# A layer of attention and quantized FFN on eight cores: weight tiles quantized in pairs, norms by four tasks, more buffers, and held-back first value products

**Profiler page.** The page is one execution under the profiler, slowest core; times in us unless marked ns, Lnnn a source line. Parts: engine busy times, 40 slices in busy tenths (PEclk is TensorE's granted clock), DMA queues, the critical chain, the costliest instruction groups (busy, mean ns, idle before and its releaser), DMA issues.

```text
span 2249.5 us, 40380 instructions; the slowest of 8 cores (2224.6 to 2249.5 us)
## 1 busy us (share of the span) xinstructions
PE 1785.5 (79%) x10516; PEld 684.3 (30%) x10688; DVE 1379.8 (61%) x2112; ACT 1373.6 (61%) x1507; POOL 881.0 (39%) x728
## 2 busy tenths in 40 slices
PE   5788688898899877678878888787676666659998
PEld 2344233333333322222222222222222222224443
DVE  6556766666577667766666677655665644524444
ACT  3334377777677766658767877688777666640010
POOL 3665423256576556335444444334344410000000
PEclk9899899999999998889989999899899879779999
DMA  5445234464455475856565655555988899953564
GB/s 150 114 115 143 83 98 125 123 166 117 119 151 149 122 148 146 184 122 167 134 159 153 172 149 146 158 132 152 219 222 182 207 242 218 229 140 89 194 236 159
DMA packets 273981, 350.59 MB, mean 156 GB/s; under 512 B 115168, under 2 KB 192992, under 8 KB 271584
## 3 DMA queue, kind: packets, MB, share of 16 engines
q1 hardware_dynamic: 248624, 336.42, 57.5%
q10 hardware_dynamic: 25136, 11.58, 2.8%
HBM read 198.74 MB, written 136.45 MB: 149 GB/s over the span
## 4 chain that ended last, share of the span: by engine, by line
PE 37%; DVE 19%; DMA 11%; issue 11%; ACT 9%; SPq 6%; POOL 4%; ACTq 1%; DVEq 1%; POOLq 0%
PE JJ L804 10%; PE SC L1228 7%; ACT arena L880 7%; PE OO L788 6%; PE JJ L423 5%; PE SC L765 4%; DMA arena<-ug_scr 3%; DVE arena L956 2%; DMA arena<-arena 2%; DVE arena L354 2%; DMA t_scr<-arena 2%; DMA rr_scr<-rc 2%; SPq L453 2%; SPq L524 2%; DVE arena L370 2%
## 5 line engine op out<-in xcount | busy, mean ns | idle before, releaser
L880 ACT ACTIVATE arena<-SC,nbias 128x1024 bf16<-128x1024 f32 x1024 | 1084.5, 1123 | 314.3 <-PE SC L767 180.5
L788 PE MATMUL OO<-arena 64*128 64x512 bf16 x4096 | 644.6, 397 | 55.6 <-DVE arena L896 51.6
L765 PE MATMUL SC<-arena 64*128 64x512 bf16 x1024 | 405.7, 399 | 193.6 <-ACT arena L880 179.1
L767 PE MATMUL SC<-arena 64*128 64x512 bf16 x1024 | 410.7, 403 | 0.0
L804 PE MATMUL JJ<-arena 128*128 128x512 bf16 x1453 | 377.4, 392 | 13.4 <-issue 8.0
L423 PE MATMUL JJ<-arena 128*128 128x512 bf16 x715 | 205.8, 417 | 116.2 <-DVE nst L500 66.3
L788 PEld LDWEIGHTS OO<-arena 64*128 64x128 bf16 x4096 | 197.3, 97 | 256.3 <-issue 171.9
L765 PEld LDWEIGHTS SC<-arena 64*128 64x128 bf16 x1024 | 97.5, 96 | 530.7 <-issue 491.2
L443 POOL TENSOR_TENSOR arena<-arena 128x512 bf16<-128x512 bf16 x96 | 106.0, 1104 | 355.8 <-ACT arena L435 347.3
L461 POOL TENSOR_TENSOR arena<-arena 128x512 bf16<-128x512 bf16 x96 | 119.6, 1246 | 209.2 <-DMA arena<-arena 197.6
L804 PEld LDWEIGHTS JJ<-arena 128*128 128x128 bf16 x1536 | 128.9, 99 | 237.8 <-issue 128.8
(11 more groups left out here) (107 smaller groups left out, 1970.8 us busy)
## 6 DMA issues: line engine op xcount, KB each, us to landing
ug_scr<-arena SPq DMA_DIRECT2D x192, 256.0 KB, 4.5
arena<-ug_scr SPq DMA_DIRECT2D x96, 512.0 KB, 7.8
t_scr<-arena SPq DMA_DIRECT2D x96, 512.0 KB, 8.4
arena<-wug SPq DMA_DIRECT2D x48, 512.0 KB, 5.5
arena<-t_scr SPq DMA_DIRECT2D x48, 512.0 KB, 9.4
arena<-t_scr SPq DMA_DIRECT2D x16, 1536.0 KB, 8.0
arena<-arena SPq DMA_DIRECT2D x384, 32.0 KB, 2.4
v_scr<-arena SPq DMA_DIRECT2D x64, 192.0 KB, 2.4
```

The lines of the kernel that those rows point to most:

```text
L765: PE.matmul(sc[:, 0:512], kk[0:64, hd, s * 128:(s + 1) * 128], qd[0:64, :], start=True, stop=True, tile_position=(0, 0))
L767: PE.matmul(sc[:, 512:1024], kk[64:128, hd, s * 128:(s + 1) * 128], qd[64:128, :], start=True, stop=True, tile_position=(64, 0)).then_inc( ...
L788: mm = PE.matmul(acc, vt[r:r + 64, ch, 64 * hd:64 * hd + 128], pt[r:r + 64, u * 512:(u + 1) * 512], start=(s == 0 and u == 0), stop=(s == ...
L880: AC.activation(P[n % 3], SC[n % 2], AF.Exp, bias=nbias[:, h % 4:h % 4 + 1], scale=0.125).then_inc(a_exp, 1)
```

**Old kernel.**

| what | us |
|---|---|
| median of 2 runs | 2240.71 (2237.56 to 2243.86) |
| the profiled execution, its time | 2250.55 |
| its span, slowest core (fastest core) | 2249.5 (2224.6) |
| busy PE, DVE, ACT, POOL | 1785.5, 1379.8, 1373.6, 881.0 |

**Reference program.**

```python
xn = layernorm(x)
q, k, v = xn @ Wq.T + bq, xn @ Wk.T + bk, xn @ Wv.T + bv     # 16 heads
q, k = rope(q), rope(k)
s = softmax(q @ k.T / 8) @ v ;  s = s @ Wo.T + bo
# FFN: qdq = scale by max|.|/32767 over the whole tensor, round, scale back
f = qdq(xn)
up, gate = qdq(f @ wq4(w_up).T), qdq(f @ wq4(w_gate).T)      # wq4: 4 bits, blocks of 32
o = qdq(qdq(gate * round16(sigmoid(gate))) * up)
y = x + s * silu(o @ wq4(w_down).T)
```

**Patch.** Weight tiles go in pairs: VectorE takes the maxima of both tiles (two pieces, two steps apart), one set of small operations makes the scales of both, and the two roundings follow as pieces of their own, so one block of eight operations becomes five pieces over eight steps. WI has two buffers and WB three. Four tasks, now 8 steps apart in three groups a pair of heads, share one norm; a projection waits for the copy of the task before it. P has five buffers; the first value products of a block start one step later, at step 16b+3, and catch up two a step. TO and rc have three buffers, and the division's steps lie further apart. Room for this comes from the rotary tables, two of which stay in SBUF (each reloaded for its task group) in place of eight, and the product with the sine table is written over KX.

```diff
-    return (r // 12 + 1) * 128 + 2 + 10 * (r % 12)
+    u = r % 12
+    return (r // 12 + 1) * 128 + 2 + 42 * (u // 4) + 8 * (u % 4)
-RC_AT, REC_AT, RR_AT, RB_AT, OB_AT, OS_AT = 24, 28, 31, 35, 39, 42
+RC_AT, REC_AT, RR_AT, RB_AT, OB_AT, OS_AT = 24, 30, 33, 38, 44, 47
+def v_step(n):
+    b, j = divmod(n, 16)
+    return max(n + 1, 16 * b + 3 + j // 2) if b else n + 1
...
     def sp_tab_load(g):
+        if g >= 2:
+            SY.wait_ge(p_t2, tasks_to(g - 2))
+            SY.wait_ge(p_t1, tasks_to(g - 2))
...
     def pe_proj(q, half):
-                PE.wait_ge(d_nr, q)
+                PE.wait_ge(a_kb, q)
+                if q % 4 == 0:
+                    PE.wait_ge(d_nr, q // 4)
...
-    def pe_norm(q):
-        PE.wait_ge(p_sq, q + 1)
+    def pe_norm(u):
+        PE.wait_ge(p_sq, 4 * u + 4)
...
-            if n >= 18 and (n - 2) % 16 == 0:
-                values(n - 2)
-            if n >= 1 and (n < 16 or (n - 1) % 16 != 0):
-                values(n - 1)
+            for m in VALUES_AT.get(n, ()):
+                values(m)
...
-                if n >= 3:
-                    AC.wait_ge(pe_pv, n - 2)
+                if n >= NPB:                     # NPB = 5
+                    AC.wait_ge(pe_pv, n - NPB + 1)
...
-            b, r = divmod(n - 17, 16)
-            if r == 0 and 0 <= b < NBLK:
+            for b in block_at(n, 18):
                 block_out(b)
...
-            for k in w_at(n):
-                dv_w(k)
+            for d in (0, 2):
+                if n - d in STEP_W:
+                    dv_w_max(2 * STEP_W[n - d] + d // 2)
+            if n - 4 in STEP_W:
+                dv_w_scales(STEP_W[n - 4])
+            for d in (6, 8):
+                if n - d in STEP_W:
+                    dv_w_round(2 * STEP_W[n - d] + (d - 6) // 2)
```

More of the change, by code:

```diff
@@ L48, with tasks_to @@
 NTASK = len(TASKS)
+NTAB = 8 + 6 * 8
+def tasks_to(g):
+    return sum(1 for t in TASKS if t[3] <= g)
 def q_tasks_to(p):
@@ L63, in task_step, with norm_step @@
     r = q - NFT
-    return (r // 12 + 1) * 128 + 2 + 10 * (r % 12)
+    u = r % 12
+    return (r // 12 + 1) * 128 + 2 + 42 * (u // 4) + 8 * (u % 4)
 STEP_TASK = dict((task_step(q), q) for q in range(NFT, NTASK))
+def norm_step(u):
+    return task_step(4 * u + 3) + 8
+STEP_NORM = dict((norm_step(u), u) for u in range(NFT // 4, NTASK // 4))
 def ug_step(j):
@@ L98, with wl_step @@
 STEP_PB = dict((pb_step(t), t) for t in range(NP))
[L101 to L118, removed]
-RC_AT, REC_AT, RR_AT, RB_AT, OB_AT, OS_AT = 24, 28, 31, 35, 39, 42
+NPB = 5
+NWB = 3
+W_LEAD, W_APART = 18, 15
+W_ORDER = [0, 1] + [w for _, w in sorted([(ug_step(4 * w), w) for w in range(2, 48)]
+                                         + [(24 + 24 * v, 48 + v) for v in range(24)])]
+WPOS = dict((w, k) for k, w in enumerate(W_ORDER))
+W_PAIR = [0] + [min(ug_step(4 * w) - W_LEAD if w < 48 else NSTEP for w in W_ORDER[2 * m:2 * m + 2])
+                for m in range(1, 36)]
+for m_ in range(34, 0, -1):
+    W_PAIR[m_] = min(W_PAIR[m_], W_PAIR[m_ + 1] - W_APART)
+def wl_step(k):
+    return W_PAIR[k // 2 - 1] + 9 + k % 2 if k >= 4 else 0
+WC = [0, 0]
+for k_ in range(2, 72):
+    w_ = W_ORDER[k_]
+    s_ = W_PAIR[k_ // 2] + 8 + 2 * (k_ % 2)
+    WC.append(max(WC[-1], s_, ug_step(4 * (w_ - NWB) + 3) + 3 if NWB <= w_ < 48 else 0))
+STEP_W = dict((W_PAIR[m], m) for m in range(1, 36))
+STEP_WC = {}
+for k_ in range(2, 72):
+    STEP_WC.setdefault(WC[k_], []).append(k_)
+STEP_WL = {}
+for k_ in range(2, 72):
+    STEP_WL.setdefault(wl_step(k_), []).append(k_)
+RC_AT, REC_AT, RR_AT, RB_AT, OB_AT, OS_AT = 24, 30, 33, 38, 44, 47
 def block_at(n, lag):
@@ L131, in ob_step @@
     return 16 * b + OB_AT
+def v_step(n):
+    b, j = divmod(n, 16)
+    return max(n + 1, 16 * b + 3 + j // 2) if b else n + 1
+VALUES_AT = {}
+for n_ in range(NSTEP):
+    VALUES_AT.setdefault(v_step(n_), []).append(n_)
 def ev_slot(j):
@@ L191, in build_core @@
     sb = lambda nm, shp, dt: nc.alloc_sbuf_tensor(nm, shp, dt).ap()
-    ARENA = 228096
+    ARENA = 227072
     oEX = 211712
@@ L219, in build_core @@
     QD = [carve(oQD + k * 1024, BF16, 512) for k in range(3)]
-    P = [carve(oP + k * 2048, BF16, 1024) for k in range(3)]
-    TO = [carve(oT + k * 2048, F32, 512) for k in range(2)]
+    P = [carve(oP + k * 2048, BF16, 1024) for k in range(3)] + [carve(oEX + 2048 + k * 2048, BF16, 1024) for k in range(2)]
+    TO = [carve(oT + k * 2048, F32, 512) for k in range(2)] + [carve(oEX + 11264, F32, 512)]
     RB = carve(oRB, F32, 512)
@@ L228, in build_core @@
     WS = [carve(oWS + k * 4096, F32, NC, 128) for k in range(2)]
-    WI = carve(oWI, I8, NC, 128)
-    WB = [carve(oWB + k * 2048, BF16, NC, 128) for k in range(2)]
+    WI = [carve(oWI, I8, NC, 128), carve(oEX + 8192, I8, NC, 128)]
+    WB = [carve(oWB + k * 2048, BF16, NC, 128) for k in range(2)] + [carve(oEX + 6144, BF16, NC, 128)]
     WDO = carve(oWDO, BF16, NC, 128)
[L232 to L237, removed]
+    wm = carve(oEX + 9216, F32, 256)
+    wmt = carve(oEX + 10240, F32, 256)
+    wg8 = carve(oWSM, F32, 64)
+    ws8 = carve(oWSM + 256, F32, 64)
+    wr8 = carve(oWSM + 512, F32, 64)
+    wsf = [carve(oWSM + 768 + k * 512, F32, 128) for k in range(2)]
     X32 = carve(oWSM + 2432, F32, 32)
@@ L240, in build_core @@
     KB = [carve(oKQ + k * 1024, BF16, 512) for k in range(2)]
-    SQB = carve(oKQ + 2048, BF16, 512)
+    SQB = [carve(oKQ + 2048, BF16, 512), carve(oKQ + 4096, BF16, 512)] + [
+        carve(oEX + 13312 + k * 1024, BF16, 512) for k in range(2)]
     T1B = carve(oKQ + 3072, BF16, 512)
-    T2B = carve(oKQ + 4096, BF16, 512)
     QST = carve(oKQ + 5120, BF16, 512)
     KX = [carve(oEX + k * 1024, BF16, 512) for k in range(2)]
-    TAB = [carve(oTAB + k * 2048, BF16, 2, 512) for k in range(2)] + [
-        carve(oEX + 2048 + k * 2048, BF16, 2, 512) for k in range(6)]
+    TAB = [carve(oTAB + k * 2048, BF16, 2, 512) for k in range(2)]
     WKQ = carve(oWKQ, BF16, 2, NC, 128)
@@ L281, in build_core @@
     ugm = sb("ugm", [128, 96], F32)
-    bst = sb("bst", [128, 32], F32)
-    rc = sb("rc", [128, 8], F32)
+    bst = sb("bst", [128, 64], F32)
+    rc = sb("rc", [128, 12], F32)
     ps = lambda nm: nc.alloc_psum_tensor(nm, [128, 1024], F32).ap()
@@ L327, in dv_step, with dv_mark @@
         DV.wait_ge(d_small, small[0])
+    def dv_mark(inst):
+        inst.then_inc(d_small, 1)
+        small[0] += 1
+        return small[0]
     def dv_allmax(col, k, out):
@@ L344, in w_src @@
         return wug_d[w] if w < 48 else wdn_d[w - 48]
+    w_seen = {}
     def sp_w_load(k):
@@ new lines, in dv_w_max, with dv_w_scales @@
+        if k >= 2 and k % 2 == 0:
+            DV.wait_ge(d_wi, k)
+        w_seen[k] = dv_mark(DV.tensor_reduce(wm[:, (k % 2) * 128:(k % 2) * 128 + 128].unsqueeze(2),
+                                             WS[k % 2].rearrange("p c o -> p o c"), AX.X, ALU.max,
+                                             apply_absolute_value=True))
+    def dv_w_scales(m):
+        DV.wait_ge(d_small, w_seen[2 * m + 1])
+        dv_step(DV.transpose(wmt, wm))
+        dv_step(DV.tensor_reduce(wg8.unsqueeze(2), wmt.rearrange("p (g e) -> p g e", e=4), AX.X, ALU.max))
+        if m >= 1:
+            DV.wait_ge(p_w, 2 * m)
+        dv_step(DV.tensor_scalar(ws8, wg8, 1.0 / 7.0, 1e-12, ALU.mult, ALU.max))
+        at = dv_mark(DV.reciprocal(wr8, ws8))
+        for h in range(2):
+            dv_mark(DV.transpose(wsf[h].rearrange("p (g e) -> p g e", e=4),
+                                 ws8[:, h * 32:h * 32 + 32].unsqueeze(2).broadcast_to((128, 32, 4))))
+        DV.wait_ge(d_small, at)
+        w_seen[2 * m] = dv_mark(DV.transpose(wm.rearrange("p (g e) -> p g e", e=4),
+                                             wr8.unsqueeze(2).broadcast_to((128, 64, 4))))
@@ L373, in pl_w, with dv_w_round @@
+    def dv_w_round(k):
+        DV.wait_ge(d_small, w_seen[k - k % 2])
+        if k >= 2:
+            DV.wait_ge(p_wc, k - 1)
+        DV.tensor_tensor(WI[k % 2], WS[k % 2],
+                         wm[:, (k % 2) * 128:(k % 2) * 128 + 128].unsqueeze(1).broadcast_to((128, NC, 128)),
+                         ALU.mult).then_inc(d_wi, 1)
     def pl_w(k):
-        w = WORD[k][1]
+        w = W_ORDER[k]
         PL.wait_ge(d_wi, k + 1)
         if w < 48:
-            if w >= 2:
-                PL.wait_ge(pe_ug, 4 * (w - 1))
-            dst = WB[w % 2]
+            if w >= NWB:
+                PL.wait_ge(pe_ug, 4 * (w - NWB + 1))
+            dst = WB[w % NWB]
@@ L388, in sp_wd_store @@
     def sp_wd_store(k):
-        v = WORD[k][1] - 48
+        v = W_ORDER[k] - 48
         cg, hb = divmod(v, 8)
@@ L400, in kq_bank, with norm_bank, sp_tab_load @@
         return J0 if q < NFT and q % 2 == 0 else J1
-    def norm_bank(q):
-        return OHI if q < NFT else J1
+    def norm_bank(u):
+        return OHI if u < NFT // 4 else J1
     def sp_wk_load(p):
         SY.dma_start(wkq_of(p), wkq_d[p]).then_inc(ld_wk[p % 2], 16)
-    def sp_tab_load(T):
```

(145 more changed lines are left out.)

47 lines of the change are left out of this document (15 added, 32 removed).

**Effect.** New time over old: 0.9553, so faster.

| kernel | us, median of all its runs | ratio to the kernel before, 95% interval |
|---|---|---|
| before | 2249.96 (10 runs) | 1 |
| with the change | 2150.09 (11 runs) | 0.9553 [0.9526, 0.9579] |

The change made the kernel faster, by 0.0447 of 2249.96 = 100.6 us. In some runs of these programs one die had a lower clock and took some per cent longer; the medians in the tables hold such runs, while the ratios, and the differences worked out from them (0.001 is 2.25 us), do not.

The account below looks back on a forecast made before the run. The prediction saw no full engine in the attention part, only waits between in-order engines. Terms of 39 + 44 + 12 = 95 us, less 5, gave 90 us off 2240.71: 2150 us, range 2080 to 2215.

Parts of the forecast that it names:

- The norm wait: Projections: TensorE waits 77.4 us for VectorE's norm of the task before; the change removes this, half counted, 39 us.
- The halving: Projections: only half of the 77.4 us reaches the end, since ACT and VectorE would limit part of that time.
- TensorE's clock: Attention part, 750 to 1500 us: granted clock given as 0.92, with no term in the sum.
- Five buffers and held-back values: Block ends: with shorter VectorE pieces, hide most waits; half of ACT's 31.7 and 57.1 us for free buffers counted, 44 us.
- The longer chain: Division chain: removes most of the 20.9 us in which ACT's queue waits for a store; 12 us counted.
- Quantizing in pairs: VectorE's quantizing: smaller sets of operations come off VectorE, which is no limit by itself; no term.
- 5 us taken back for the DMA share of the last stretch: Last stretch: bytes move at DMA share 0.89, not lightened since the change reloads tables; 5 us off the gain.
- The way to a slower kernel: SyncE's in-order queue: table loads waiting for GpSimd delay stores and loads, 1.5 us for each of 48 reloads; about 2300 us.

**Why the prediction met the time, and which of its steps failed.**

The main cause of the gain is that a projection no longer waits for VectorE's norm of the task before. With that part alone put into the old kernel the ratio is 0.9666, which is 75 of the 100.6 us; without it, and all else in place, 65 us are lost. TensorE runs its program in order, so the projection's wait for VectorE (83.4 us in steps 305 to 720, the stretch in which gate tiles pass through VectorE; none after) held back the scores behind it, and with them the exponentials, which waited 128.1 us for scores there before and 66.2 after. In both runs the steps of the tasks moved with the norms, so their part in this is not separated.

The predicted 2150 us stood against a measured 2150.09, and that near a hit is luck: the prediction took 90 us from 2240.71, the median of two runs, where ten runs gave 2249.96 and the change was worth 100.6; and terms that were off cancelled.

- **The norm wait, "I take half of it as reaching the end", 39 us.** The mechanism was right, the size was not: alone it measured 75 us, 73 in steps 305 to 720 and 10 in the front, with some given back later. The halving itself held: with the norms alone TensorE's idle time in that stretch fell from 149 to 107 us, half of the 83.4 us of waiting, as its wait for the exponentials rose from 44 to 83 us. The term that was missing is TensorE's clock. The prediction named it, 0.92, and gave it no price; the same work of TensorE took 602 us instead of 632, as the granted clock of the stretch went from 0.908 to 0.938 (0.950 with the whole change). Idle time and clock went together: 149 us idle at 0.911 with the buffers added and the norm wait in place, 114 at 0.939 with the pairs added too, 87 at 0.950 with all of it; no run held one of the two still.
- **The front.** It had no term, and the stretch up to the first exponential became 20 us shorter (271 to 251). With the norms alone it was 261, and with the weight tiles one at a time 260, so both have a part in it.
- **Five buffers and held-back values, 44 us, half of the waits for a free buffer.** The step failed as an additive gain. Buffers, chain and reloads together, without norms by four and pairs, earned nothing (1.0011), though the wait for a buffer fell from 33.9 to 0.7 us in steps 305 to 720; what the reloads took back of it is not known. With the whole change this wait fell from 54.9 to 1.2 us from step 720 on, but the time became exponentials' waits for scores (43.7 to 102.5 on the slowest cores), and TensorE still waited for the sums (medians of cores 39 and 37 us); steps 720 to 1008 gained 2 us. Beside the norms by four the buffers do earn something: with three buffers put back the ratio was 0.9756, 46 us worse, on a wide interval (0.9593 to 0.992; the faster run was 30 us worse).
- **The longer chain, 12 us.** With two buffers of sums and the old steps of the division put back the loss was 26 us, so the term was too small, or the third buffer earned the rest; the two were moved together. From step 720 on ACT then stood 32 to 54 us for the store of the divisors, against 8 to 31 with the change. That the faster kernel reaches these steps before its DMAs have landed is my reading; no run shows it by itself.
- **Quantizing in pairs, no term.** VectorE was no limit by its busy time, as said, but its lateness was what the norm waited for: weight tiles filled 29.4 of the 83.4 us of waiting, gate tiles 19.8. Pairs earned 38 us where the norm wait stood, and 18 us where it was gone. The Trainium skill, Perfetto Trace Analysis, section "Optimizing Scalar/DVE Operations", says that where ScalarE or VectorE isn't saturated but causes bubbles on other engines, breaking up its instructions may let work finish sooner; this case's traces agree, with VectorE busy for 526.79 of 781 us, and with the norm wait at 89.5 us with whole tiles and 37.3 with pieces, in two runs that differ in the pairs alone.
- **5 us taken back for the DMA share of the last stretch.** No run tested it. From step 720 to the last exponential the share was 0.89 before and after, on the slowest cores.
- **The way to a slower kernel: a table load that waits for GpSimd holds up SyncE's queue, about 2300 us.** Its price, 1.5 us a reload, had no row behind it. The wait is there, 101.8 us of SyncE in steps 305 to 720, and the first DMA of an exchange between partitions was issued 1.6 us after its copy, against 0.13 before (medians); but with the reloads and tasks 10 steps apart it was 0.13 as well, and the kernel is faster all the same. What the reloads cost in time was not tried.

Put back one at a time the parts cost 65, 18, 46 and 26 us, 155 in all, for a change worth 100.6. They don't add: each part earns what the others leave open. The Trainium skill, Perfetto Trace Analysis, section "Optimization Strategy", says that the same gap repeating on the engine that should be saturated can mean that there is too little SBUF or PSUM for the next tile, as by the number of buffers; that is borne out here only in part, as the buffers, with chain and reloads, gave 1.0011 without the norms by four, and were worth some 46 us beside them.

What now limits steps 305 to 720 is less sure. On the slowest core GpSimd waits 154.0 us for the exchange of halves between partitions (74.8 before; medians of cores 119 and 61). Its last DMA takes 4.3 us to land (2.3 before, medians), at a DMA share of 0.77 against 0.61; it took 4.5 us with the norms alone, where no table is reloaded, so the reloads are not needed for that. A part of TensorE's remaining 90 us of idle time (696 less 605.71) may hang on it, but no run took it away.

```profile
SPq L463 <- POOL arena L521: 101.8, 26, 9.5
```

This is the longest wait of SyncE's queue in that stretch after the change; L463 is the table load's wait.

**What to carry to other kernels.**

Look for a wait of the engine on whose program the others hang, for a tiny result of an engine that is late, and batch such results, so that one wait in four is left and it has steps of slack. Here 83 us of waiting taken away made the stretch 73 us shorter, but not because it came through whole: half of it came back as waits for the next engine, and 30 us came from TensorE's own matmuls at a higher granted clock. So give the clock a term where a change takes idle time off TensorE, and don't add buffers to the sum until the wait ahead of them is gone. One part alone, and each part put back, are both needed: here they told 75 and 65 us for the norms, but 0 (with chain and reloads) and 46 or 26 for the buffers.

**What the runs showed of the hardware.**

The same VectorE operation took very different times, and which one went with what GpSimd did beside it. An operation of the gate tiles and the instructions around one time of it, in the kernel before (the first fence: ns, least, median and most, in steps 305 to 720; the second: the timeline):

```profile
L955 DVE TENSOR_SCALAR arena<-arena x48: 682/695/2642, 815.4 to 1527.8; 128x1024 int16<-128x1024 f32 x48
```

```profile
1074.46 2.13 POOL L386 TENSOR_TENSOR arena<-arena 128x1024 bf16<-128x1024 bf16 x1
1074.51 0.69 DVE L905 TENSOR_REDUCE ugm<-arena 128x1 f32<-128x512 f32 x1 [0.18 <-DVE nst L500]
...
1075.12 2.03 DVE L955 TENSOR_SCALAR arena<-arena 128x1024 int16<-128x1024 f32 x1
```

The maximum L905 took its usual 0.69 us beside GpSimd's L386; L955, whose median is 0.695, took 2.03 and ended 0.56 us after L386 did. So it goes throughout: of the 48 times of L955 in the stretch on this core, 26 took 0.68 to 0.70 us; the 22 others took 0.83 to 2.64, and each of these began while a GpSimd instruction ran and ended 0.55 us after that instruction's end, while all 97 times of L905 took 0.65 to 0.69 us, beside GpSimd or not. The Trainium skill, SBUF — State Buffer, section "Who interferes with whom", says that only the port pair shared by VectorE and GpSimd causes contention, and that it is an exclusive lock; by these rows L955 behaves as if it waited for such a lock, and L905 as if it did not need it. No run took GpSimd's operation away to test it. The 32 KB pieces of the exchange between partitions took a median of 4.5 us to land after the change against 2.4 before, at shares of the main DMA queue of 65.0% and 57.5% of the span.
